# Context one stage later, right behind the scores; norms of the halves in another bank

### What is the reference?

```python
def _layer(x, ...):
    h = shift_token(x)                       # half of the channels one token later
    q, k, v = split(h @ wqkv)                # 8 heads of 64
    q, k = rotary_xpos(l2norm(q) * qs, l2norm(k) * ksc)
    x = x + local_attention(q, k, v) @ wo    # windows of 64 tokens, each sees itself and the one before
    h = layernorm(shift_token(x)) * lg + lb
    a, g = split(h @ w1 + b1)
    return x + (a * gelu(g)) @ w2 + b2
...
x = x + 0.5 * _L0_ffn_ref(_layernorm(x), ...)    # first half, two layers
x = x + _L0_attn_ref(_layernorm(x), ...)         # mixer
x = x + 0.5 * _L0_ffn_ref(_layernorm(x), ...)    # second half, two layers
```

### What does the change do?

The context of a tile moves one stage later and up, from the end of the stage to the place right behind the scores (of a tile two later), ahead of the transposed probabilities; its copy on ScalarE moves from behind the exponentials to ahead of the probability copies. In the last stage two contexts are made, the second at the old place. The norms' matrix products move from bank 6 to bank 7, and the center product from ahead of the values to behind them; the waits for variance and norm go from the context to the output projection. The value buffers become four instead of three, the fourth in free space of the arena. Left out below: the count of initial writes (11 to 12), and the loop that clears the fourth buffer.

```diff
@@ -103,7 +103,7 @@
         exp_half = sb("exp_half", [P, 2 * H])
         vk = sb("vk", [P, 2 * T])
         kT = vk[:, 0:1024].rearrange("p (j s c) -> p j s c", j=4, s=4)
-        v, vmix = ([vk[:, at + INNER * i:at + INNER * (i + 1)].rearrange("p (h d) -> p h d", h=H) for i in range(3)]
+        vmix, v = ([vk[:, at + INNER * i:at + INNER * (i + 1)].rearrange("p (h d) -> p h d", h=H) for i in range(3)]
                    for at in (1024, 1024 + 3 * INNER))
         ssum = sb("ssum", [P, 2 * H])
         smax = sb("smax", [P, 2, 2 * H])
@@ -194,6 +194,7 @@
         qT = take(4, P)
         prob = take(2, 4, P)
         pT = take(2, 4, P)
+        v.append(take(H, DH))
         take = carver(XS_AT, XT_AT)
         gel = take(FB, CHUNK)
         hid = take(FB, CHUNK)
@@ -562,16 +563,14 @@
                 pe.wait_ge(s_vm[t % 3], 32 * (t // 3 + 1))
                 if t:
                     pe.wait_ge(s_eo, t)
-                if norm_at(m, k) is not None:
-                    pe.wait_ge(s_vare, norm_at(m, k)[0] + 1)
-                if norm_at(m, k - 1) is not None:
-                    pe.wait_ge(s_yn, norm_at(m, k - 1)[0] + 1)
+                if downs_at(k - 1) is not None:
+                    pe.wait_ge(s_fin, c0 + downs_at(k - 1) + 1)
                 if downs_at(k) is not None:
-                    pe.wait_ge(s_fin, c0 + downs_at(k) + 1)
+                    pe.wait_ge(s_hid, FB * (c0 + downs_at(k)) + FB)
                 for j in range(4):
                     for r in range(2):
                         h = 2 * j + r
-                        for w, vv in ((0, vmix[t % 3]), (1, v[t % 3])):
+                        for w, vv in ((0, vmix[t % 3]), (1, v[t % 4])):
                             last = pe.matmul(OB[DH * r:DH * (r + 1), j * P + WIN * w:j * P + WIN * (w + 1)],
                                              vv[:, h, :], pT[:, r, j, WIN * w:WIN * (w + 1)],
                                              start=True, stop=True, skip_group_check=True)
@@ -584,6 +583,10 @@
                 pe.wait_ge(s_eo, t + 1)
                 if t:
                     pe.wait_ge(s_res, t)
+                if norm_at(m, k) is not None:
+                    pe.wait_ge(s_vare, norm_at(m, k)[0] + 1)
+                if norm_at(m, k - 1) is not None:
+                    pe.wait_ge(s_yn, norm_at(m, k - 1)[0] + 1)
                 if downs_at(k) is not None:
                     pe.wait_ge(s_hid, FB * (c0 + downs_at(k)) + FB)
                 if m == 0 and i == 0:
@@ -595,25 +598,25 @@
 
             def center_chunk(k):
                 n, outer, c = norm_at(m, k)
-                if done(k - 4):
-                    pe.wait_ge(s_eo, t0 + done(k - 4))
+                if done(k - 5):
+                    pe.wait_ge(s_res, t0 + done(k - 5))
+                if m == 0 and k == 4:
+                    pe.wait_ge(s_bc, 1)
                 if n:
                     pe.wait_ge(s_yn, n)
-                if c:
-                    pe.wait_ge(s_fin, c0 + c)
                 if outer is not None:
                     ready(outer)
-                    norm_center(pe, n, OB, main(outer))
+                    norm_center(pe, n, OT, main(outer))
                 else:
                     pe.wait_ge(s_hsh, 32 * (c0 + c + 1))
-                    norm_center(pe, n, OB, hsh)
+                    norm_center(pe, n, OT, hsh)
 
             def spread_chunk(k):
                 n = norm_at(m, k)[0]
-                if done(k - 3):
-                    pe.wait_ge(s_eo, t0 + done(k - 3))
+                if done(k - 4):
+                    pe.wait_ge(s_res, t0 + done(k - 4))
                 pe.wait_ge(s_vare, n + 1)
-                norm_spread(pe, n, OB)
+                norm_spread(pe, n, OT)
 
             def ups(c, k):
                 l = c // CHUNKS
@@ -627,18 +630,20 @@
                         pe.wait_ge(s_sqk, t0 + done(k))
                     elif f == 1:
                         pe.wait_ge(s_res, t0 + done(k - 4))
-                        pe.wait_ge(s_eo, t0 + done(k - 3))
+                        pe.wait_ge(s_eo, t0 + done(k - 4))
                     else:
                         pe.wait_ge(s_exp, t0 + done(k - 2))
                     up_block(pe, l, f)
 
             def downs(c):
                 pe.wait_ge(s_hid, FB * (c0 + c) + FB)
+                pe.wait_ge(s_eo, t0 + done(4 * c + 6))
                 down_blocks(pe, c // CHUNKS)
 
             def bias_up():
 
                 pe.wait_ge(s_w1, 16 * (DEPTH + 1))
+                pe.wait_ge(s_yn, norm_at(0, 2)[0] + 1)
                 for l in range(DEPTH):
                     for f, (at, w) in enumerate(HB):
                         for g in range(2):
@@ -660,20 +665,22 @@
                     transposes(k - 2)
                 if live(k):
                     queries_keys(k)
-                if norm_at(m, k) is not None:
-                    center_chunk(k)
                 if norm_at(m, k - 1) is not None:
                     spread_chunk(k - 1)
                 if live(k - 1):
                     values(k - 1)
+                if norm_at(m, k) is not None:
+                    center_chunk(k)
                 if live(k - 2):
                     scores(k - 2, k)
+                if live(k - 4):
+                    context(k - 4, k)
                 if live(k - 3):
                     prob_transposes(k - 3)
                 if downs_at(k) is not None:
                     downs(downs_at(k))
                 if norm_at(m, k) is not None:
-                    norm_var(pe, norm_at(m, k)[0], OB)
+                    norm_var(pe, norm_at(m, k)[0], OT)
                 if m == 0 and k == 3:
                     bias_up()
                 if m == 0 and k == 33:
@@ -681,7 +688,7 @@
                     norm_var(pe, MIX_N[1], KB)
                 if live(k - 4):
                     out_project(k - 4, k)
-                if live(k - 3):
+                if k == STEPS - 1:
                     context(k - 3, k)
                 if m == 0 and k == 32:
                     pe.wait_ge(s_sqq, RUN)
@@ -774,11 +781,11 @@
             def value_copy(i):
                 t = t0 + i
                 act.wait_ge(s_v, t + 1)
+                if t > 3:
+                    act.wait_ge(s_pv, t - 3)
                 if t > 2:
-                    act.wait_ge(s_pv, t - 2)
-                if t > 1:
-                    act.wait_ge(s_vm[(t - 2) % 3], 32 * ((t - 2) // 3 + 1))
-                act.activation(v[t % 3][:, :, :], TQ[:, :].rearrange("p (h c) -> p h c", h=H),
+                    act.wait_ge(s_vm[(t - 3) % 3], 32 * ((t - 3) // 3 + 1))
+                act.activation(v[t % 4][:, :, :], TQ[:, :].rearrange("p (h c) -> p h c", h=H),
                                ACT.Copy).then_inc(s_ev, 1)
 
             def context_copy(i):
@@ -831,20 +838,22 @@
                 if m == 0 and k == 33:
                     norm_square(act, MIX_N[0], QB, xcols(xa, 0))
                     norm_square(act, MIX_N[1], KB, xcols(xa, 1))
+                if live(k - 1):
+                    value_copy(k - 1)
                 if norm_at(m, k) is not None:
                     n, outer, c = norm_at(m, k)
-                    norm_square(act, n, OB, norm_dst(outer))
-                if live(k - 1):
-                    value_copy(k - 1)
+                    norm_square(act, n, OT, norm_dst(outer))
                 if live(k):
                     square(k, QB, 0, s_rq, s_sqq)
                     square(k, KB, INNER, s_rk, s_sqk)
+                if live(k - 4):
+                    context_copy(k - 4)
                 if live(k - 3):
                     prob_copy(k - 3, 0, TK, s_p0, s_ep0)
                     prob_copy(k - 3, 1, TQ, s_p1, s_ep1)
                 if live(k - 2):
                     exponent(k - 2)
-                if live(k - 3):
+                if k == STEPS - 1:
                     context_copy(k - 3)
                 if ups_at(k) is not None:
                     gelus(ups_at(k))
@@ -954,7 +963,7 @@
                     rotate(k, KB, 1, s_k, s_rk)
                 if norm_at(m, k - 1) is not None:
                     n, outer, c = norm_at(m, k - 1)
-                    norm_scale(dve, n, OB, norm_dst(outer))
+                    norm_scale(dve, n, OT, norm_dst(outer))
                 if live(k - 2):
                     row_max(k - 2)
                 if m == 0 and k == 33:
@@ -964,7 +973,7 @@
                     squares_sum(k)
                     clip(k)
                 if norm_at(m, k) is not None:
-                    norm_vare(dve, norm_at(m, k)[0], OB)
+                    norm_vare(dve, norm_at(m, k)[0], OT)
                 if downs_at(k) is not None:
                     finish_chunk(dve, c0 + downs_at(k))
                 if m == 0 and k == 3:
@@ -1092,8 +1101,8 @@
                 sp.wait_ge(s_ev, t + 1)
                 if t > 2:
                     sp.wait_ge(s_pv, t - 2)
-                sp.dma_start(vmix[t % 3][0:64, :, :], v[t % 3][0:64, :, :]).then_inc(s_vm[t % 3], 16)
```

(7 more changed lines are left out.)

### Where does the old version spend its time?

How to read it: one execution, slowest core, us unless ns; L and a number is a source line. 1 busy time by engine, 2 the same in 40 slices (tenths; PEclk the granted TensorE clock), 3 DMA queues, 4 the chain that set the end, 5 groups by cost and what they waited for, 6 DMA issues and landing times. The chain is left out here.

```text
span 898.6 us, 22946 instructions
## 1 busy us (share of the span) xinstructions
PE 817.5 (91%) x8866; PEld 542.1 (60%) x8866; DVE 624.9 (70%) x1230; ACT 586.5 (65%) x1749; POOL 507.9 (57%) x239
## 2 busy tenths in 40 slices
PE   4789999999999998988989958999999999999986
PEld 2366656666666666744568625766666666666652
DVE  3799878879998988627153347786776768687532
ACT  1477888787878786614531228877778777878750
POOL 4878848585867676101000058885868676676600
PEclk9999999999999999999989989999999999999998
DMA  6233311111121111046475411121211212121110
GB/s 211 54 81 95 131 36 38 37 36 43 31 48 25 37 25 39 10 113 163 123 219 157 165 36 43 42 47 27 49 33 41 48 25 49 25 49 25 37 37 23
DMA packets 55841, 57.31 MB, mean 64 GB/s; under 512 B 5387, under 2 KB 40629, under 8 KB 55349
## 3 DMA queue, kind: packets, MB, share of 16 engines
q1 hardware_dynamic: 55732, 55.84, 23.7%
HBM read 27.25 MB, written 3.41 MB: 34 GB/s over the span
## 5 line engine op out<-in xcount | busy, mean ns | idle before, releaser
L1036 POOL TENSOR_TENSOR arena<-arena 128x1024 f32<-128x1024 f32 x64 | 151.0, 2360 | 141.8 <-DVE arena L881 140.9
L1043 POOL TENSOR_TENSOR rn<-smax,exp_half 128x16 f32<-128x16 f32 x64 | 187.5, 2930 | 20.3 <-DVE smax L920 18.0
L800 ACT ACTIVATE arena<-bank,mx 128x128 f32<-128x128 f32 x512 | 180.2, 397 | 1.5 <-DVE mx L890 1.5
L374 POOL TENSOR_TENSOR rstd<-vare,exp_half 128x4 f32<-128x4 f32 x28 | 29.4, 1053 | 204.7 <-DVE vare L368 204.7
L1051 POOL TENSOR_TENSOR arena<-arena,rn 128x1024 f32<-128x1024 f32 x64 | 128.9, 2014 | 5.0
L800 ACT ACTIVATION_READ_ACCUMULATOR arena<-bank,mx 128x1 f32 x512 | 122.3, 239 | 0.0
L890 DVE TENSOR_REDUCE mx<-bank 128x4 f32<-128x512 f32 x128 | 82.1, 683 | 25.4 <-PE bank L531 23.6
L879 DVE TENSOR_TENSOR arena<-bank,arena 128x512 f32<-128x512 f32 x128 | 87.4, 683 | 14.4 <-PE bank L475 13.5
L902 DVE TENSOR_TENSOR arena<-arena,rsum 128x512 f32<-128x512 f32 x128 | 94.2, 777 | 2.2
L418 PE MATMUL bank<-arena,w 128*128 128x512 f32 (+1 forms) x192 | 91.6, 624 | 2.5 <-DVE xa L385 0.9
L575 PE MATMUL bank<-arena,vk 128*64 128x64 f32 x2048 | 76.5, 227 | 14.0 <-ACT arena L772 8.2
(11 more groups left out here) (171 smaller groups left out, 1495.0 us busy)
## 6 DMA issues: line engine op xcount, KB each, us to landing
vk<-vk SPq DMA_DIRECT2D x128, 128.0 KB, 2.3
arena<-kpad SPq DMA_DIRECT2D x32, 512.0 KB, 7.0
arena<-xa SPq DMA_DIRECT2D x32, 128.0 KB, 2.3
arena<-xb SPq DMA_DIRECT2D x32, 128.0 KB, 2.3
arena<-in_wqkv SPq DMA_DIRECT2D x4, 768.0 KB, 5.0
rotd<-arena SPq DMA_DIRECT2D x1, 2048.0 KB, 7.8
arena<-rotd SPq DMA_DIRECT2D x2, 1024.0 KB, 8.2
x_main<-in_x SPq DMA_DIRECT2D x4, 256.0 KB, 4.1
```

The lines of the kernel that those rows point to most:

```text
L800: last = act.activation(prob[:, r, j, :], SC[r][:, j * P:(j + 1) * P], ACT.Exp, bias=mx[:, 4 * r + j:4 * r + j + 1], accum_out=esum[:, t % ...
L1036: pool.tensor_tensor(t1[t % 2], t1[t % 2], t2[t % 2], ALU.add).then_inc(s_add, 1)
L1043: pool.tensor_tensor(rn[:, :], smax[:, t % 2, :], exp_half[:, :], ALU.pow).then_inc(s_rn, 1)
```

### How fast was the old version?

| what | before |
|---|---|
| median of 3 executions | 900.84 us (893.63 to 901.37) |
| profiled execution, and its span | 900.52 us, 898.6 us |
| mean granted clock of TensorE | 0.979 |
| busy share of the span | PE 91%, DVE 70%, ACT 65%, POOL 57% |
| busy in 700 to 750 us (of 50.00) | PE 49.71, DVE 38.33, ACT 40.57, POOL 33.95 |
| busy in 250 to 300 us (of 50.00) | PE 48.83, DVE 46.12, ACT 39.30, POOL 35.53 |

### What was predicted before the run?

The prediction took TensorE to bound the kernel behind the warm-up; 16 us won on shape switches against 26 us lost to two waits, partly taken up elsewhere, made about 7 us slower: 908 us, range 890 to 922.

### Faster or slower?

New time over old: 1.0736, so slower.

| what | before | after |
|---|---|---|
| median of 4 executions | 900.77 us | 965.88 us (963.04 to 968.15) |
| ratio, with its 95% interval | | 1.0736 (1.0702 to 1.077) |
| profiled execution, and its span | 900.52 us, 898.6 us | 963.04 us, 960.9 us |
| mean granted clock of TensorE | 0.979 | 0.967 |
| TensorE's waits, summed over the list of waits | 74.2 us | 124.7 us |

The change is slower, as forecast, but by 65 us and not by 7. First the lists of what TensorE waited for, before and after: line, releaser, us in all, times, longest us.

A forecast was written before the change was run, and what follows sets the result against it.

The forecast's parts named there:

- TensorE bounds the kernel, and one switch between operand shapes in each stage goes: On TensorE, context right behind the scores: one of two 0.15 us extras per stage goes; 0.25 us a stage, 16 us over 64.
- The exponentials begin 2.9 us behind the scores' end instead of 1.6, and the second up block waits about 1.0 us for them in 12 chunks: On ScalarE, context copy ahead of probability copies: exponentials end 1.3 us later; second up block loses about 1.0 us in 12 chunks.
- The output projection waits about 1.0 us for the variance in 14 chunks: Later exponentials delay VectorE's scaling, rotation, row maximum and variance; output projection, in the same bank, waits 1.0 us in 14 chunks.
- Part of the loss is taken up elsewhere.: Whole kernel: part of the 26 us lost to the two added waits is absorbed elsewhere, leaving about 7 us slower.
- the claim that later exponentials only shift VectorE's work: On VectorE: later exponentials delay scaling, rotation, row maximum and variance; priced as about 1.0 us of waiting in 14 chunks.
- the same sum: Whole kernel: 26 us lost to two waits against 16 won, part of the loss taken up elsewhere, giving 908 us.

### Why was the prediction right in direction and far off in size?

The main cause of the measured loss is a meeting on VectorE that the prediction didn't have. With the change the exponentials end later, and VectorE's scaling of the probabilities, which starts at their end, moves in many stages from beside GpSimd's power to beside GpSimd's scaling of queries and keys. There a pair of two such operations took 3.00 us instead of 1.29; 31 of the 128 operations took over 2 us instead of 0.69, and before the change 7. With one more wait, which keeps GpSimd's scaling back until VectorE is done, the changed kernel took 911.96 instead of 965.88 us: 54 of the 65 us. And with GpSimd's power cut to half its columns, so that the two meet in the kernel before, that kernel became slower, 911.5 us against 900.26. With the norms' bank and the buffers changed and the context left in place the mean of this scaling was 804 ns, against 777 before and 1088 behind the whole change, so most of the meeting came with the context and its copy; which of the two brings it no run separates.

The Trainium skill names the place in "SBUF — State Buffer", section "Who interferes with whom": a VectorE instruction with two inputs in SBUF contends with a GpSimd instruction that reads SBUF, and one of the two is held back in full. The traces agree for GpSimd's scaling: VectorE's scaling reads probabilities and sums from SBUF, and one that began at 769.61 inside GpSimd's (769.44 to 771.46) ended at 772.00, 2.39 us later. They do not agree for GpSimd's power, which reads 16 columns of SBUF in 2.91 us: beside it no scaling took over 0.70 us, before the change or after, and the measurement decides. The rotation, which reads one of its inputs from PSUM, was not held back: in the kernel before one began at 719.56, inside GpSimd's scaling (719.35 to 721.40), and took its usual 0.68 us.

Step by step:

- **TensorE bounds the kernel, and one switch between operand shapes in each stage goes.** Right in kind, too large in size. The forecast was 0.25 us a stage and 16 us in all, from rows of the chain of waits in which transposes behind 64-wide matmuls took 0.58 us and others 0.44. Those rows go by the modelled ends. From start to start, in stages without a wait there, the transposes L499 behind the output projection take 0.44 us where those behind the context took 0.49, and the output projection takes 0.89 where it took 0.99 ahead of the context; scores and context take 0.97 and 1.13 us and did not shrink (0.97 and 1.10 to 1.13 before). That is at most 0.15 us a stage, 10 us over 64. In sum it does not show: with the same wait of GpSimd in both, TensorE was busy for 814.6 us in the changed kernel and 808.5 in the one before, at mean granted clocks of 0.984 and 0.988. That a change between the engine's tiling modes drains it stands in the Trainium skill too, in "TensorEngine Tiling (Array Packing)", "Tiling Modes". The trace agrees in so far as these 0.05 and 0.10 us went with the switches; the drain itself it does not show.
- **The exponentials begin 2.9 us behind the scores' end instead of 1.6, and the second up block waits about 1.0 us for them in 12 chunks.** Right without the meeting: 2.8 us in the stage read. With it the exponentials began 4.1 us behind the scores' end. The block's wait was 11.0 us in 12 times, with the meeting and without.
- **The output projection waits about 1.0 us for the variance in 14 chunks.** Here the forecast failed: a later start of VectorE's work was priced, 14 us in all, and a longer duration was not. With the meeting the wait was 22.8 us in 16 times, without it 5.6. That 14 lies between the two is luck.
- **The context's copy, in the same stage as its reader, costs nothing.** This was left out of the sum. It cost 21.1 us in 21 waits with the meeting, and 3.7 in 9 without: the squares ahead of the copy wait for the rotation, and the rotation for the scaling of the probabilities.
- **The values wait for the query copy.** Left out too, 12.9 us with the meeting and without, against 2.2 before. The query copy stands behind the exponentials on ScalarE and moves with them.
- **"Part of the loss is taken up elsewhere."** The opposite happened. Behind a wait of 1.87 us for the variance TensorE's granted clock stood at 0.61 of full speed for 4.40 us. Of nine waits of this length at this place five were followed by such a stretch, and four by full speed; with the meeting taken out these waits were 0.5 us at most, and behind one of 0.35 us the clock stayed at 1.00. Of the 52 us between the changed kernel's span with the meeting and without, 35 are waiting and 17 are longer busy time.

So the step that failed is the claim that later exponentials only shift VectorE's work: each operation was priced at its duration before, at a new time at which it ran beside something else. What the runs showed in its place is the meeting, worth 54 us. Without it the same sum (908 us forecast, with 26 us of loss and 16 of gain) is close to the 912 us measured, mostly by luck: the gain was smaller, the wait for the variance was smaller (5.6 us, not 14) and two waits were missing (12.9 and 3.7 us). What isn't settled is how the last 21 us, between the changed kernel and the one before when both are free of the meeting, divide between the order on ScalarE and the norms' bank; 21.8 us more of waiting are most of the 25.4 us between their profiled spans. With the norms and the buffers changed and the context left in place the kernel took 919.54 us, but there the variance was waited for at another point of the stage.

### What carries over to other kernels?

When a change moves the start of an operation on VectorE, look up in the other engines' timelines what it will now run beside, GpSimd above all, and price it with a duration from a stage where the two met; the largest duration of its group (2.4 us against a median of 0.69 here, in the kernel before already) shows that such stages can exist. A wait that keeps an idle GpSimd back from a busy VectorE can be a gain: it made the kernel before 1% faster as well. And a short wait ahead of TensorE in a busy kernel can cost twice, once as a wait and once by the clock behind it (here 1.87 us, and by my estimate 1.7 more behind it).

### What was not expected of the hardware?

- Waits of 1.1 to 1.9 us for the variance, behind small products of one column, were followed in many stages by 4.3 to 4.4 us at a granted clock of 0.60 to 0.67 (five of nine waits of 1.86 or 1.87 us in the changed kernel, eight of twelve of 1.10 or 1.11 us with the context left in place), and in the others by 1.00; behind a wait of 0.35 us at the same place it stayed at 1.00.
- A GpSimd with 77 us less to do (431.2 against 507.9 us busy) made the kernel 1.4% slower.
- In two meetings (at 758.3 and 769.0 us of the changed kernel), GpSimd lost little (2.02 and 2.29 us instead of 1.90), and VectorE much (3.00 us instead of 1.29 for a pair).
- GpSimd's power, busy for 2.91 us on 16 columns of SBUF, did not hold VectorE's scaling back in either kernel (0.70 us at most beside it).
